# Matrix roots by Newton-Schulz: 14 steps with their own factors, two matrices in turn, copies on ScalarE

**Profile.** How to read it: one execution, slowest core, us unless ns; L and a number is a source line. 1 busy time by engine, 2 the same in 40 slices (tenths; PEclk the granted TensorE clock), 3 DMA queues, 4 the chain that set the end, 5 groups by cost and what they waited for, 6 DMA issues and landing times. The chain is left out here.

```text
span 4975.6 us, 70697 instructions
## 1 busy us (share of the span) xinstructions
PE 4325.8 (87%) x26514; PEld 1326.0 (27%) x26514; DVE 3676.5 (74%) x4195; ACT 3120.4 (63%) x5565; POOL 1629.0 (33%) x894
## 2 busy tenths in 40 slices
PE   3989999999997767399999999999999999678888
PEld 1222222222221643122222222222222222223332
DVE  6999899989992347677777777777777777278774
ACT  1888788887885325177766666666777666434443
POOL 1111111111110013133344444444334443346666
PEclk7999999999996887599999999999999999889999
DMA  2212213212211224211111111011111110111211
GB/s 60 53 42 67 49 42 68 51 44 63 51 38 35 68 76 169 68 36 44 42 44 44 40 40 35 22 44 44 44 42 44 44 36 13 39 52 66 72 57 54
DMA packets 140187, 253.74 MB, mean 51 GB/s; under 512 B 56144, under 2 KB 56144, under 8 KB 139728
## 3 DMA queue, kind: packets, MB, share of 16 engines
q1 hardware_dynamic: 139856, 249.35, 18.5%
HBM read 155.27 MB, written 85.13 MB: 48 GB/s over the span
## 5 line engine op out<-in xcount | busy, mean ns | idle before, releaser
L640 DVE TENSOR_REDUCE c_mx<-banks 128x2 f32<-128x1024 f32 x1280 | 1536.5, 1223 | 535.8 <-PE banks L452 333.7
L545 ACT ACTIVATE c_e<-banks 128x512 f32<-128x512 f32 x2560 | 1387.8, 595 | 686.9 <-PE banks L478 325.1
L640 DVE TENSOR_REDUCE a_mx<-banks 128x2 f32<-128x1024 f32 x1024 | 1220.4, 1222 | 154.5 <-PE banks L444 141.1
L545 ACT ACTIVATE a_e<-banks 128x512 f32<-128x512 f32 x2048 | 1110.7, 595 | 270.1 <-PE banks L468 251.7
L493 PE MATMUL banks<-a_e,a_vs 128*32 128x512 f32 x4096 | 569.5, 629 | 0.0
L493 PE MATMUL banks<-c_e,c_vs 128*32 128x512 f32 x4096 | 546.4, 605 | 0.0
L395 POOL TENSOR_TENSOR c_esum<-c_e,c_esum 128x1024 f32<-128x1024 f32 x224 | 527.0, 2353 | 41.3 <-ACT c_e L545 21.8
L444 PE MATMUL banks<-a_stack 48*128 48x512 f16 x2048 | 391.1, 393 | 108.6 <-DVE a_mx L640 67.7
L444 PE MATMUL banks<-c_stack 48*128 48x512 f16 x2048 | 385.3, 393 | 89.1 <-DVE c_mx L640 65.7
L468 PE MATMUL banks<-a_stack 50*128 50x512 f16 x2048 | 409.5, 396 | 48.0 <-ACT a_e L545 42.1
L468 PE MATMUL banks<-c_stack 50*128 50x512 f16 x2048 | 398.8, 386 | 24.2 <-ACT c_e L545 18.1
(11 more groups left out here) (314 smaller groups left out, 4876.1 us busy)
## 6 DMA issues: line engine op xcount, KB each, us to landing
a_stack<-q_halves SPq DMA_DIRECT2D x96, 128.0 KB, 3.4
a_stack<-k_halves SPq DMA_DIRECT2D x96, 128.0 KB, 6.9
c_stack<-q_halves SPq DMA_DIRECT2D x96, 128.0 KB, 4.4
c_stack<-k_halves SPq DMA_DIRECT2D x96, 128.0 KB, 5.8
a_res<-in_x SPq DMA_DIRECT2D x16, 512.0 KB, 4.2
a_xin<-in_x SPq DMA_DIRECT2D x16, 512.0 KB, 4.5
q_halves<-a_parts SPq DMA_DIRECT2D x16, 512.0 KB, 3.0
k_halves<-a_parts SPq DMA_DIRECT2D x16, 512.0 KB, 2.8
```

The source lines that it names most:

```text
L545: nc.scalar.activation(e[q % 4][:, 2 * i + h, :], bank_of(n - 1 + h), ACT.Exp).then_inc(st_free, 1)
L640: nc.vector.tensor_reduce(mx[j % 2][:, :, i, qc, half], slot[:, :, :], AX.X, ALU.max).then_inc(mr_free, 1)
```

**Old kernel.**

| what | value |
|---|---|
| device time, median of 3 runs | 4960.7 us (4957.57 to 4984.99) |
| the profiled execution, span | 4975.6 us (the profile gives no other time for it) |
| TensorE busy (matmul) | 4325.8 us, 87% |
| VectorE busy | 3676.5 us, 74% |
| ScalarE busy | 3120.4 us, 63% |
| GpSimd busy | 1629.0 us, 33% |
| `whiten`, from its first VectorE instruction to its last | 1696.79 to 1806.21 us |

**Task.**

```python
def _L1_conv_ref(c_A, s_B):
    GROUPS = 8
    EPS = 0.01
    ...
    cg, c_cov, c_mu = _group_stats(c_A, G, eps)
    sg, s_cov, s_mu = _group_stats(s_B, G, eps)
    c_e, c_v = jnp.linalg.eigh(c_cov)
    s_e, s_v = jnp.linalg.eigh(s_cov)
    whitening = jnp.einsum('gik,gk,gjk->gij', c_v, c_e ** (-0.5), c_v)
    coloring = jnp.einsum('gik,gk,gjk->gij', s_v, s_e ** 0.5, s_v)
    colored = jnp.einsum('gij,gjk,gkm->gim', coloring, whitening, cg)
    styleized = colored.reshape(C, M) + s_mu
    return jnp.transpose(styleized.reshape(C, N, H, W), (1, 0, 2, 3))
```

**Change tried.** The 24 equal steps become 14, each with factors of its own. `root_factors` computes them from bounds on the singular values: it keeps an interval [low, high] for them, starts from [1e-4, 1], chooses for each step the cubic that maps the interval best towards 1, and ends when the interval is narrower than 1e-6. By this rule there are 14 steps. A step is now T = I - take[k] Z Y with a constant per step; the scale that each step leaves out is gathered in `gain` and applied once at the end (the last VectorE scaling).

The loops are written out. Each matrix gets PSUM banks of its own (`p_t[s]`, `p_yz[s]`) and semaphores of its own (`zy_made`, `t_ready`, `yz_made`, `yz_ready`). TensorE's order in a step is: Z Y of matrix 0, Z Y of matrix 1, the four products of matrix 0, the four of matrix 1, each behind a wait for its own matrix. VectorE forms T for each matrix. The copy from PSUM to SBUF is done by ScalarE, one of 128x256 for each matrix in place of one of 128x512 on VectorE for both. The tile `three` and its setup instruction go, and the first Z Y waits for the first scaled matrix alone.

```diff
--- before.py
+++ after.py
@@ -22,7 +22,7 @@
 STYLES = 4
 CG = 16
 EPS_COV, EPS_GN = 0.01, 1e-6
-ROOT_STEPS = 24
+LEAST_ROOT, TOP_SHARE, CLOSE = 1e-4, 0.65, 1e-6
 
 class Batch:
 
@@ -849,11 +849,28 @@
             nc.tensor.matmul(gram[0][:, 0:P], apart_t[:, :], apart_t[:, :], start=True, stop=True).then_inc(end_gram, 1)
 
 
+def root_factors():
+
+    low, high, out = LEAST_ROOT, 1.0, []
+    while high - low > CLOSE:
+        top = max(((high * high + high * low + low * low) / 3.0) ** 0.5, TOP_SHARE * high)
+        raw = [s * (3.0 * top * top - s * s) for s in (low, high, top)]
+        b = 2.0 / (raw[2] + min(raw[:2]))
+        out.append((3.0 * top * top * b, b))
+        low, high = b * min(raw[:2]), b * raw[2]
+    return out
+
+
 def whiten(nc, M, shared, mean, cov, move, offset):
 
 
 
 
+    factors, gain, take = root_factors(), 1.0, []
+    for first, third in factors:
+        take.append(-gain * gain * third / first)
+        gain *= first / 2.0
+    last = len(factors) - 1
     with ExitStack() as ctx:
         sb = lambda name, shape: ctx.enter_context(nc.sbuf_tensor(f"w_{name}", shape, F32))
         sem = lambda name: nc.alloc_semaphore(f"w_{name}")
@@ -865,13 +882,13 @@
         ratio = sb("ratio", [P, 1])
         root = sb("root", [P, 1])
         power = sb("power", [P, 1])
-        three = sb("three", [P, P])
         ridge = sb("ridge", [P, P])
         yz = sb("yz", [P, 2, 2, P])
         t = sb("t", [P, 2, P])
-        p_trace, p_t, p_yz, p_end = [shared["bank_pairs"][i // 2][:, i % 2, :] for i in range(4)]
-        setup, diagonal_ready, trace_ready, first_ready = sem("setup"), sem("diagonal_ready"), sem("trace_ready"), sem("first_ready")
-        zy_made, t_ready, yz_made, yz_ready = sem("zy_made"), sem("t_ready"), sem("yz_made"), sem("yz_ready")
+        p_trace, p_end = [shared["bank_pairs"][2][:, i, :] for i in range(2)]
+        p_t, p_yz = [[shared["bank_pairs"][n][:, i, 0:2 * P] for i in range(2)] for n in range(2)]
+        setup, diagonal_ready, trace_ready = sem("setup"), sem("diagonal_ready"), sem("trace_ready")
+        zy_made, t_ready, yz_made, yz_ready = ([sem(f"{name}{s}") for s in range(2)] for name in ("zy_made", "t_ready", "yz_made", "yz_ready"))
         ratio_ready, root_ready, product, moved, offset_made = (
             sem("ratio_ready"), sem("root_ready"), sem("product"), sem("moved"), sem("offset_made"))
         block = ctx.enter_context(nc.Block())
@@ -879,41 +896,38 @@
         @block.vector
         def _(dve):
             nc.vector.memset(power[:, :], 0.5).then_inc(ratio_ready, 1)
-            nc.vector.tensor_scalar(three[:, :], M["ident"], 0.75, None, ALU.mult).then_inc(setup, 1)
             nc.vector.tensor_scalar(ridge[:, :], M["ident"], EPS_COV, None, ALU.mult).then_inc(setup, 1)
             for s in range(2):
                 nc.vector.tensor_tensor(a[:, s, :], cov[s], M["block"], ALU.mult).then_inc(setup, 1)
-            dve.wait_ge(setup, 4)
+            dve.wait_ge(setup, 3)
             for s in range(2):
                 nc.vector.tensor_tensor(a[:, s, :], a[:, s, :], ridge[:, :], ALU.add).then_inc(setup, 1)
-            dve.wait_ge(setup, 6)
+            dve.wait_ge(setup, 5)
             for s in range(2):
 
                 nc.vector.tensor_tensor(own[:, :], a[:, s, :], M["ident"], ALU.mult).then_inc(setup, 1)
+                dve.wait_ge(setup, 6 + 2 * s)
+                nc.vector.tensor_reduce(diagonal[:, s:s + 1], own[:, :], AX.X, ALU.add).then_inc(setup, 1)
                 dve.wait_ge(setup, 7 + 2 * s)
-                nc.vector.tensor_reduce(diagonal[:, s:s + 1], own[:, :], AX.X, ALU.add).then_inc(setup, 1)
-                dve.wait_ge(setup, 8 + 2 * s)
             nc.vector.tensor_copy(yz[:, 0, 1, :], M["ident"]).then_inc(diagonal_ready, 1)
             nc.vector.tensor_copy(yz[:, 1, 1, :], M["ident"]).then_inc(diagonal_ready, 1)
             dve.wait_ge(trace_ready, 1)
             nc.vector.tensor_copy(trace[:, :], p_trace[:, 0:2]).then_inc(setup, 1)
+            dve.wait_ge(setup, 10)
+            nc.vector.reciprocal(inverse[:, :], trace[:, :]).then_inc(setup, 1)
             dve.wait_ge(setup, 11)
-            nc.vector.reciprocal(inverse[:, :], trace[:, :]).then_inc(setup, 1)
-            dve.wait_ge(setup, 12)
             for s in range(2):
 
-                nc.vector.tensor_scalar(yz[:, s, 0, :], a[:, s, :], inverse[:, s:s + 1], None, ALU.mult).then_inc(yz_ready if s else first_ready, 1)
+                nc.vector.tensor_scalar(yz[:, s, 0, :], a[:, s, :], inverse[:, s:s + 1], None, ALU.mult).then_inc(yz_ready[s], 1)
             nc.vector.tensor_tensor(ratio[:, :], trace[:, 1:2], inverse[:, 0:1], ALU.mult).then_inc(ratio_ready, 1)
-            with dve.Fori(0, ROOT_STEPS) as k:
-                dve.wait_ge(zy_made, k + 1)
+            for k in range(last + 1):
                 for s in range(2):
-                    nc.vector.scalar_tensor_tensor(out=t[:, s, :], in0=p_t[:, P * s:P * s + P], scalar=-0.25, in1=three[:, :],
-                                                   op0=ALU.mult, op1=ALU.add).then_inc(t_ready, 1)
-                dve.wait_ge(yz_made, k + 1)
-                nc.vector.tensor_copy(yz[:, :, :, :].rearrange("p s y c -> p (s y c)"), p_yz[:, :]).then_inc(yz_ready, 1)
+                    dve.wait_ge(zy_made[s], k + 1)
+                    nc.vector.scalar_tensor_tensor(out=t[:, s, :], in0=p_t[s][:, 0:P], scalar=take[k], in1=M["ident"],
+                                                   op0=ALU.mult, op1=ALU.add).then_inc(t_ready[s], 1)
             dve.wait_ge(product, 1)
             dve.wait_ge(root_ready, 1)
-            nc.vector.tensor_scalar(move, p_end[:, 0:P], root[:, :], None, ALU.mult).then_inc(moved, 1)
+            nc.vector.tensor_scalar(move, p_end[:, 0:P], root[:, :], gain * gain, ALU.mult, ALU.mult).then_inc(moved, 1)
             dve.wait_ge(offset_made, 1)
             nc.vector.tensor_tensor(offset, mean[1], p_trace[:, 0:1], ALU.subtract).then_inc(moved, 1)
 
@@ -922,26 +936,31 @@
 
             pool.wait_ge(ratio_ready, 2)
             nc.gpsimd.tensor_tensor(root[:, :], ratio[:, :], power[:, :], ALU.pow).then_inc(root_ready, 1)
+
+        @block.scalar
+        def _(act):
+            for k in range(last + 1):
+                for s in range(2):
+                    act.wait_ge(yz_made[s], k + 1)
+                    nc.scalar.activation(yz[:, s, :, :].rearrange("p y c -> p (y c)"), p_yz[s], ACT.Copy).then_inc(yz_ready[s], 1)
 
         @block.tensor
         def _(pe):
             pe.wait_ge(diagonal_ready, 2)
             nc.tensor.matmul(p_trace[:, 0:2], M["block"], diagonal[:, :], start=True, stop=True).then_inc(trace_ready, 1)
-            pe.wait_ge(first_ready, 1)
-            with pe.Fori(0, ROOT_STEPS) as k:
-
-                pe.wait_ge(yz_ready, k + 1)
+            for k in range(last + 1):
                 for s in range(2):
-                    mm = nc.tensor.matmul(p_t[:, P * s:P * s + P], yz[:, s, 1, :], yz[:, s, 0, :], start=True, stop=True)
-                mm.then_inc(zy_made, 1)
-                pe.wait_ge(t_ready, k * 2 + 2)
+                    pe.wait_ge(yz_ready[s], k + 1)
+                    nc.tensor.matmul(p_t[s][:, 0:P], yz[:, s, 1, :], yz[:, s, 0, :], start=True, stop=True).then_inc(zy_made[s], 1)
                 for s in range(2):
+                    pe.wait_ge(t_ready[s], k + 1)
                     for part in range(2):
-                        dst, m = p_yz[:, P * (2 * s + part):P * (2 * s + part) + P], yz[:, s, part, :]
+                        dst, m = p_yz[s][:, P * part:P * part + P], yz[:, s, part, :]
                         nc.tensor.matmul(dst, m, t[:, s, :], start=True, stop=False)
                         mm = nc.tensor.matmul(dst, t[:, s, :], m, start=False, stop=True)
-                mm.then_inc(yz_made, 1)
-            pe.wait_ge(yz_ready, ROOT_STEPS + 1)
+                    mm.then_inc(yz_made[s], 1)
+            for s in range(2):
+                pe.wait_ge(yz_ready[s], last + 2)
 
             nc.tensor.matmul(p_end[:, 0:P], yz[:, 0, 1, :], yz[:, 1, 0, :], start=True, stop=True).then_inc(product, 1)
             pe.wait_ge(moved, 1)
```

**Estimate beforehand.** The roots were taken as serial, paid in full, with TensorE and VectorE taking turns: 103.3 us to become 44.4, plus 0.3 at the start, 59.2 us off the median 4960.7, giving 4901.5 us; range 4887 to 4928.

**After the run.** Run time went down by 1.1%.

The changed kernel took 4910.4 us (median of 4 runs, 4894.86 to 4921.22) where the kernel before took 4959.17 (4 runs, 4957.57 to 4984.99); the ratio is 0.9885, 95% interval 0.9858 to 0.9911, that is 44 to 70 us less. The forecast was 4901.5 us, 59.2 less than the 4960.7 known then.

The account below looks back on a forecast made before the run.

Parts of the forecast that it names:

- The stage is serial and its gain arrives: Roots, 103.3 us: nothing else runs beside them, so what they save, 59.2 us, is saved in full.
- The step at 2.4 GHz: One step of the roots in the new order: 2.73 us walked, 2.8 taken, bounds 2.35 and 3.2, against 4.13 before.
- The copy: ScalarE's 128x256 copy out of PSUM in each step: 0.37 us, bounds 0.29 and 0.47; a place beside VectorE's factor, not cheaper.
- The step at 1.2 GHz: One step of the roots at the lower clock, same walk: 4.7 us.
- The clock's rise: In the roots: 11.3 us after the first product as before, so 2.4 slow steps, then 11.6 at 2.8 us.
- The rival that had the clock up from the start: Roots wholly at 2.4 GHz: 39.8 us, gain 63.8, 4896.9 us; chance 6 in 100.
- The start: Ahead of the roots: one setup operation less and a wait for one scaled matrix only, 0.3 us saved, bounds 0 and 0.5.
- Unrolling: Loops as straight code on TensorE, VectorE and ScalarE: issue pauses taken as 0, bounds 0 and 10 us.
- The median: Whole kernel: the same 59.2 us taken off the median of 4960.7, giving 4901.5 us.
- A clock that stays low: Rival, roots: all 14 steps at 4.7 us, 66.4 us, gain 37.2, 4923.5 us; chance 6 in 100.
- No overlap: Rival, roots: matrices don't overlap, every hand-over exposed, steps of 5.0 us, gain 29.8, 4930.9 us; chance 5 in 100.
- The gate without a fast clock: Rival, next stage: TensorE stays at 1.2 GHz through the gate, up to 83 us lost, 4984.5 us; chance 3 in 100.

Follow-up runs that it names:

- early products: Changed kernel with eight products more on TensorE ahead of the roots, into a bank nobody reads; single run 4894.1 us, roots 41.1 us.
- the first six of the experiments: Changed kernel measured again without edit against the kernel before: 4917.45 us (6 runs) against 4962.56 (11 runs), ratio 0.9886.
- the last five: Changed kernel measured once more without edit against the kernel before: 4895.32 us (5 runs) against 4958.59 (7 runs), ratio 0.9872.
- one matrix after the other: Changed kernel with TensorE's order turned: first product and four products of matrix 0, then those of matrix 1; single run 4931.86 us, roots 53.2 us.

**Why the prediction was right, and where it was off.**

The kernel is faster by the mechanism that was forecast, and the measured time lies in the range. That the range takes in both levels of the first attention is luck: it was made wide for the step and the clock, and the levels were not foreseen. Step by step:

- *The stage is serial and its gain arrives.* Right. At equal levels of the first attention the kernels differ by 64.8 and 65.5 us, without that stage by 61.7 to 63.3, the changed stage by 63.0, and no stage behind it changed by more than 3 us in the traces of the changed kernel.
- *The step at 2.4 GHz.* The walk gave 2.73 us, the value taken 2.8; measured 2.75. Of the 0.07 added for waits already met at most 0.02 was there. One reading was 0.01 off: by the earlier trace rows the first two rows behind a wait take 1798.06 - 1797.73 = 0.33 to the next, not 0.32. The wait forecast, matrix 1 for ScalarE's copy, is the one that the timeline names, and 0.63 us between the two first products came out at 0.64.
- *The copy.* 0.37 us taken between 0.29 and 0.47; 0.383 measured. The estimate of 0.40 from the Trainium skill's "ScalarE: Activation LUTs", under "What ACT_TABLE_LOAD costs", is 0.02 too high. The rule of the same page of the Trainium skill under "Rules for kernel authors", that simple element-wise work such as add, multiply and max belongs on VectorE, does not name a copy; this float32 one took 0.42 us on VectorE, and the step 0.04 us more. What the prediction said of it, that ScalarE brings a place beside VectorE's factor, is true and worth half a microsecond.
- *The step at 1.2 GHz.* 4.7 taken; a first step of the new order that was slow to its end (early products) took 4.67. That step waits for the factor and not yet for a copy, so the walk's own terms were not met in any trace: no second step of the new order was slow.
- *The clock's rise.* The step of the prediction that failed. It was put where it was before, 11.3 us after the first product, as if it belonged to the stage's start; measured, it came after 3.6 us. In these traces it goes with TensorE's pauses, of which the new order has none up to the rise; that this is the whole cause is not shown. 2.4 slow steps became 0.8: 1.6 x (4.7 - 2.8) = 3.0 us of the 3.8 by which the gain was under-estimated; the step's 0.05 us over 13 steps is 0.65 more. The rival that had the clock up from the start came nearer by its number, a gain of 63.8 for 63.0, but by two errors that cancel: its clock stood at 0.50 for 3.6 us, and its steps were each 0.05 us too long.
- *The start.* 0.3 us; from the stage's first instruction to the first product it went from 1701.39 - 1696.79 = 4.60 to 1693.17 - 1688.91 = 4.26.
- *Unrolling.* Taken at nothing; the one pause that the groups put down to issue is 0.7 us of a weight load at the end, and TensorE's steps have none. Right.
- *The median.* 8.9 us above the forecast although the stage gave 3.8 more. The sum was taken off the median of before as if the other stages had one length. They have not: the first attention ends at two levels, by how early the clock falls there. Three of the four runs after were at the upper one, and one of the four before; of the first six of the experiments five, and four of the eleven before. Of the last five one was, of the seven before none, and these gave 63 us. The wide spread of the runs before, 4957.57 to 4984.99, was of the same size and could have raised the question.
- *The rivals.* A clock that stays low is excluded by 1.00 to the end in every trace. The argument against it counted three pauses of TensorE in each step of before; the earlier trace rows show two. A clock that goes up and down with cycling through banks, as the Trainium skill's "TensorE: Matmul & The Clock Gate" tells under "A second HAM failure mode: psum-queue depth-cycling", is not seen in any of these stages once it has risen; where pauses tell in these traces is in how late it rises. No overlap would need 5.0 us a step; even one matrix after the other takes 3.53. The gate without a fast clock did not come: 213.1 us against 212.7.

**What to carry to other kernels.**

In a stage where one engine alone works and hands over to another at each step, walk through one step with each hand-over and find the wait that is left after the change; here that gave 2.73 us for 2.75. Two independent chains issued in the order first, first, rest, rest hide each other's short steps, and which engine copies mattered far less than that order (0.04 us a step against 0.78). Before taking a gain off a median, ask which unchanged stage makes the runs differ, and compare runs in which it has the same length.

**What the runs showed of the hardware.**

The place at which TensorE's clock rose from 1.2 to 2.4 GHz went with its pauses in the roots: 11.3 and 17.8 us after the first product with pauses of 0.58 and 0.78 us in each step, 7.8 with pauses of 0.38, 6.3 with the first kind filled by useless products, 3.6 to 4.7 with no pause up to the rise. Products that filled 4.3 us ahead of the roots, behind the fall of the clock, did not bring it forward. And the clock falls in the last image of the first attention at times from 1523.9 to 1570.2 us: that stage ended at 1604.1 to 1612.9 us in the six traces with the fall by 1530, and at 1585.6 to 1588.8 in the three with the fall at 1566.9 or later. In the six the fall stood beside a wait of 1.4 to 2.0 us for a small transfer; whether the wait is its cause was not tried.
